# A kernel's prologue in another order: loads, weight halves, staging buffers, the norm's chain and who splits the weights

## What was changed

The first x is loaded before the first context; Wq is loaded and split by column halves (512 columns of all rows) in place of row halves; seven staging buffers take the place of four, three of them in the space of later x groups, whose loads wait until the chunks there have been split; the gates are loaded last, by another queue, and their tanh comes after the first iteration. The mean and variance come from one aggregating operation; GpSimd computes the power -0.5 of the variance, and one Newton step follows in place of three. GpSimd makes the low parts of chunks 1, 6 and 5, which VectorE made before, and splits in the first iteration stand ahead of the hidden layer's low part, not behind it. There are fewer of the transposes that keep TensorE busy at the start. The core of the diff:

```diff
 EPS = 1e-5
-NEWTON = 3
-LN_STEPS = 8 + 3 * NEWTON
-RSQRT_GUESS = 0x5F3759DF
+LN_STEPS = 9
+POW_STEP = 5
 WO_T = H * DH // P
...
 CHUNKS_A = ["wkv", "wq0", "wq1", "ff1_0", "ff2_0", "wo_0", "ff1_1", "ff1_2", "ff2_1", "wo_1", "ff1_3"]
-CHUNK_SLOT = {2: 7, 3: 8, 4: 10, 5: 9}
-LO_ON_POOL = (2, 4, 7, 8, 10, 9)
-HI_ORDER = (1, 2, 3, 4, 6, 5, 7, 8, 10, 9)
+CHUNK_SLOT = {0: 6, 1: 5, 2: 7, 3: 8, 4: 10, 5: 9}
+HI_SLOT = {0: 5, 1: 7, 2: 8, 3: 10, 4: 9}
+HI_ORDER = (1, 3, 2, 4, 6, 5, 7, 8, 10, 9)
 LO_PARTS = {1: 2, 2: 2, 4: 4}
-NSTAGE = 4
+CHUNK_BUFFER = (0, 1, 2, 3, 4, 5, 6, 1, 0, 2, 3)
+NSTAGE = 7
 NCA = len(CHUNKS_A)
...
             if n < NCA:
-                i = n % NSTAGE
-                return (stage[:, i, :] if i < 2 else spare[:, 0:1024] if i == 2 else slow_stage), i
+                i = CHUNK_BUFFER[n]
+                return (stage[:, i, :] if i < 2 else spare[:, 0:1024] if i == 2 else slow_stage if i == 3
+                        else xs_t[:, 1024 * (i - 2):1024 * (i - 1)]), i
             i = (3, 0, 1)[n - NCA]
...
             if c.startswith("wq"):
-                return src, wq[0][:, i, :], wq[1][:, i, :]
+                return [src.rearrange("p (k n) -> p k n", k=KT)] + [t[:, :, 512 * i:512 * i + 512] for t in wq]
             if c.startswith("ff1"):
...
             if name.startswith("wq"):
-                return [(s, Wq[i * P:(i + 1) * P, :])]
+                return [(s.rearrange("p (k n) -> p k n", k=KT),
+                         Wq.rearrange("(k p) n -> p k n", p=P)[:, :, 512 * i:512 * i + 512])]
             if name.startswith("ff1"):
...
+            def load_gates():
+                for i, v in enumerate((g_xattn, g_ffn)):
+                    sp.dma_start(gates_in[:, i:i + 1], v.rearrange("(a n) -> a n", a=1).broadcast_to((P, 1))
+                                 ).then_inc(gates_loaded, 16)
+
+            load_x(0)
             load_ctx(0)
-            load_x(0)
-            for n in range(5):
+            for n in (1, 0, 3, 2, 4):
                 load_chunk(n)
-            load_chunk(6)
             load_ctx(1)
             load_x(1)
-            load_chunk(5)
-            for n in range(7, NCA):
+            for n in (6, 5, 7, 8, 10, 9):
                 load_chunk(n)
             for g in range(2, NG):
+                if g % 2 == 0:
+                    split(sp, (4, 5, 6)[g // 2 - 1])
                 load_x(g)
+            load_gates()
...
             load_chunk(NCA)
+            split(sp, 7)
             split(sp, 8)
-            split(sp, 9)
             for g in range(1, NG - 1):
...
-                src, hi, lo = chunk_split(n)
+                parts = chunk_split(n)
                 pool.wait_ge(chunk_hi_done, HI_ORDER.index(n) + 1)
                 for i in range(4):
-                    src_i, hi_i, lo_i = [t[:, i] if len(t.shape) == 3 else t[:, 256 * i:256 * i + 256] for t in (src, hi, lo)]
+                    src_i, hi_i, lo_i = [t[:, i] if t.shape[1] == 4 else t[:, i % 2, 256 * (i // 2):256 * (i // 2) + 256]
+                                         for t in parts]
                     done = pool.tensor_tensor(lo_i, src_i, hi_i.bitcast(F32), ALU.subtract)
...
                         done.then_inc(chunk_split_done[n], 1)
+
+            def inverse_roots(call, lo, hi):
+
+                pool.wait_ge(ln_step, ln_base(call) + POW_STEP)
+                pool.tensor_tensor(ry[:, lo:hi], var[:, lo:hi], minus_half[:, lo:hi], ALU.pow).then_inc(ln_step, 1)
...
                                        ALU.mult).then_inc(probs_ready, 1)
+                    if s == 2:
+                        inverse_roots(g + 1, 4 if last else 0, 4 if first else 6)
+                    if first and s in CHUNK_SLOT:
+                        split_lo(CHUNK_SLOT[s])
...
                         expert_lo(s - 4)
-                    if first and s in CHUNK_SLOT:
-                        split_lo(CHUNK_SLOT[s])
                 if not last:
...
-            split_lo(2)
+            inverse_roots(0, 0, 4)
+            pool.wait_ge(ln_step, ln_base(0) + POW_STEP + 1)
+            pool.wait_ge(down_rows_in, 32)
+            pool.tensor_tensor(down_rows, down_rows, shared_rows, ALU.add).then_inc(down_sums_done, 1)
             pool.wait_ge(down_sums_done, 1)
             pool.dma_start(bias_copy[1], down_rows).then_inc(down_sums_stored, 16)
+            split_lo(1)
+            split_lo(2)
             split_lo(4)
...
             act.dma_start(rows[5:NROW, :], gate_w).then_inc(rows_in, 16)
-            for i, v in enumerate((g_xattn, g_ffn)):
-                act.dma_start(gates_in[:, i:i + 1], v.rearrange("(a n) -> a n", a=1).broadcast_to((P, 1))
-                              ).then_inc(gates_loaded, 16)
-
             def transposed_hi(name, g, first, last, dst):
...
                         probs_hi(u - 1, first and s == 1)
-                    if first and s == 1:
-                        split_hi(5)
-                    if first and s in CHUNK_SLOT:
-                        split_hi(CHUNK_SLOT[s])
+                    if first and s in HI_SLOT:
+                        split_hi(HI_SLOT[s])
                     if s < NU and not (first and s == 0):
...
             split_hi(1)
-            split_hi(2)
-            act.wait_ge(gates_loaded, 32)
-            act.activation(gates[:, :], gates_in[:, :], ACT.Tanh).then_inc(gates_done, 1)
-            transposed_hi("TXx", None, False, False, xnT[0])
-            split_hi(3)
             landed(act, 0)
...
                            ).then_inc(kv_hi_done, 1)
+            transposed_hi("TXx", None, False, False, xnT[0])
+            split_hi(3)
             transposed_hi("TXc", None, False, False, cnT[0])
             queries_hi(0, None, False, False)
+            split_hi(2)
             queries_hi(1, None, False, False)
...
             iteration(0, first=True)
+            act.wait_ge(gates_loaded, 32)
+            act.activation(gates[:, :], gates_in[:, :], ACT.Tanh).then_inc(gates_done, 1)
             act.sem_inc(row_copied, 1)
...
-                    dve.tensor_tensor(mean[:, c], bn[:, c, 1], bn[:, c, 4], ALU.add)
-                    dve.tensor_tensor(rt[:, c], bn[:, c, 1], bn[:, c, 4], ALU.subtract)
-                    done = dve.tensor_tensor(var[:, c], bn[:, c, 2], bn[:, c, 5], ALU.add)
+                    dve.memset(rt[:, c], 0.0)
+                    for i in range(lo, hi):
+                        done = dve.bn_aggr(moments[:, i, :], bn[:, i, :])
                 elif k == 4:
-                    done = dve.tensor_tensor(rt[:, c], rt[:, c], rt[:, c], ALU.mult)
-                elif k == 5:
-                    done = dve.scalar_tensor_tensor(var[:, c], rt[:, c], D / 4.0, var[:, c], ALU.mult, ALU.add)
-                elif k == 6:
-
-                    dve.tensor_scalar(mean[:, c], mean[:, c], 0.5, None, ALU.mult)
+
                     for at, a, b in ((slice(0, 2), 1.0, EPS), (slice(2, 4), 1.0 + EPS, EPS * EPS), (slice(4, 6), 1.0, EPS)):
                         if lo <= at.start < hi:
-                            done = dve.tensor_scalar(var[:, at], var[:, at], a / D, b, ALU.mult, ALU.add)
+                            done = dve.tensor_scalar(var[:, at], moments[:, at, 1], a, b, ALU.mult, ALU.add)
+                elif k == 6:
+                    done = dve.tensor_tensor(rt[:, c], ry[:, c], ry[:, c], ALU.mult)
                 elif k == 7:
-
-                    done = dve.tensor_scalar(ry[:, c].bitcast(I32), var[:, c].bitcast(I32), -0.5, float(RSQRT_GUESS),
-                                             ALU.mult, ALU.add)
-                elif k % 3 == 2:
-                    done = dve.tensor_tensor(rt[:, c], ry[:, c], ry[:, c], ALU.mult)
-                elif k % 3 == 0:
                     done = dve.scalar_tensor_tensor(rt[:, c], rt[:, c], -0.5, var[:, c], ALU.mult, ALU.mult)
...
-            def early_lo(n, part=0):
+            def early_lo(n):
                 src, hi, lo = chunk_split(n)
                 dve.wait_ge(chunk_hi_done, HI_ORDER.index(n) + 1)
-                if n == 1:
-                    src, hi, lo = [t[:, 512 * part:512 * part + 512] for t in (src, hi, lo)]
                 dve.tensor_tensor(lo, src, hi.bitcast(F32), ALU.subtract).then_inc(chunk_split_done[n], 1)
...
             dve.wait_ge(zeros_done, 1)
+            dve.wait_ge(x_in[0], 16)
+            for i, t in enumerate(x_tiles(0)):
+                done = dve.bn_stats(bn[:, 2 + i, :], t)
+            done.then_inc(ln_step, 1)
             dve.wait_ge(ctx_loaded, 16)
-            dve.wait_ge(x_in[0], 16)
-            for k in range(LN_STEPS):
+            for i in range(2):
+                done = dve.bn_stats(bn[:, i, :], ct[:, i, :])
+            done.then_inc(ln_step, 1)
+            for k in range(2, POW_STEP):
+                norm_step(0, k, 0, 4, 0, 0, None, None)
+            dve.wait_ge(cols_filled, 1)
+            dve.tensor_copy(cols[:, :, :], bank[0][:, 0:KT * NROW].rearrange("p (k n) -> p k n", k=KT)
+                            ).then_inc(cols_done, 1)
```

(52 more changed lines are left out.)

## The program it belongs to

```python
x = x + tanh(g_xattn[0]) * xattn(layernorm(x), ctx)   # 16 x 128 x 256
x = x + tanh(g_ffn[0]) * moe(layernorm(x))            # 8 experts, top 2, and a shared expert

def xattn(x, context):
    xn = layer_norm(x, ln_g, ln_b);  cn = layer_norm(context, cln_g, cln_b)
    q = heads(xn @ Wq) * scale                        # 16 heads of 64
    k, v = split(cn @ Wkv)                            # one head, shared by all
    out = merge(softmax(q @ k.T) @ v) @ Wo
    h, gate = split(xn @ Wff1)                        # 1024 each
    return out + silu(gate) * h @ Wff2
```

## Where the time went without the edit

| | before |
|---|---|
| median of 3 runs | 528.87 us (528.22 to 529.89) |
| span of the profiled execution | 526.1 us |
| PE busy | 496.2 us (94%) |
| DVE busy | 407.3 us (77%) |
| ACT busy | 327.4 us (62%) |
| POOL busy | 283.9 us (54%) |
| granted TensorE clock | 1.00 in every stretch looked at up to 190 us |

### Profiler output for the unedited kernel

One profiled execution on the slowest core, in us unless ns is written; L12 is line 12 of the kernel. 1 busy time (PEld: TensorE's weight loads), 2 busy tenths in 40 slices (PEclk: granted clock), 3 DMA queues, 4 the chain that ended last, 5 costly groups with the idle time before them and its releaser, 6 DMA issues.

```text
span 526.1 us, 13958 instructions
## 1 busy us (share of the span) xinstructions
PE 496.2 (94%) x4026; PEld 480.9 (91%) x4026; DVE 407.3 (77%) x1263; ACT 327.4 (62%) x1093; POOL 283.9 (54%) x325
## 2 busy tenths in 40 slices
PE   8789899999999999999999999999999999999980
PEld 7789899999999999999999999999998788999980
DVE  6887778688787878786887888787767898888860
ACT  3667556766675675667656756766585635777760
POOL 2638726454543654364545536553676343688883
PEclk9999999999999999999999999999999999999995
DMA  5660300111003010300110030004198986889863
GB/s 172 199 221 26 99 2 33 32 67 66 32 20 120 21 34 8 120 32 31 73 58 32 20 120 21 21 1 171 42 343 262 411 326 175 139 133 153 140 82 40
DMA packets 40214, 53.86 MB, mean 102 GB/s; under 512 B 4598, under 2 KB 34219, under 8 KB 39147
## 3 DMA queue, kind: packets, MB, share of 16 engines
q1 hardware_dynamic: 31856, 41.48, 23.8%
q0 software_dynamic: 8000, 11.86, 12.7%
q10 hardware_dynamic: 314, 0.01, 0.0%
HBM read 28.15 MB, written 25.21 MB: 101 GB/s over the span
## 4 chain that ended last, share of the span: by engine, by line
PE 60%; DVE 15%; DMA 9%; issue 6%; ACT 4%; POOL 2%; POOLq 1%; SPq 0%; DVEq 0%; ACTq 0%
PE bank L1599 11%; PE bank L1601 11%; PE bank L1600 11%; DMA out_x<-norm_probs,th 7%; PE bank L1683 4%; PE bank L1695 4%; PE bank L1788 4%; PE bank L1778 4%; PE bank L1699 3%; PE bank L1686 3%; PE bank L1793 2%; PE bank L1614 2%; DVE norm_probs L1039 2%; DMA spare<-in_L_xattn_Wq 2%; ACT norm_probs L843 2%
## 5 line engine op out<-in xcount | busy, mean ns | idle before, releaser
L636 POOL TENSOR_TENSOR norm_probs<-norm_probs,rden 128x512 f32<-128x512 f32 x64 | 67.4, 1053 | 103.6 <-DVE rden L1249 103.1
L1599 PE MATMUL bank<-acts,weights 128*128 128x256 f32 x384 | 109.4, 285 | 2.0 <-POOL weights L606 1.6
L1600 PE MATMUL bank<-acts,weights 128*128 128x256 f32 x384 | 108.0, 281 | 0.0
L1601 PE MATMUL bank<-acts,weights 128*128 128x256 f32 x384 | 107.7, 281 | 0.0
L843 ACT ACTIVATE norm_probs<-bank,nmax 128x128 f32<-128x128 f32 x256 | 90.4, 368 | 22.2 <-DVE nmax L1199 22.1
L641 POOL TENSOR_TENSOR acts<-uf,acts 128x256 fp32r<-128x256 f32 x64 | 47.5, 743 | 71.7 <-ACT acts L814 71.6
L1599 PEld LDWEIGHTS bank<-acts,weights 128*128 128x128 f32 x384 | 72.6, 189 | 2.9 <-issue 2.3
L1601 PEld LDWEIGHTS bank<-acts,weights 128*128 128x128 f32 x384 | 72.5, 189 | 0.0
L1600 PEld LDWEIGHTS bank<-acts,weights 128*128 128x128 f32 x384 | 72.3, 188 | 0.0
L752 POOL DMA_INDIRECT out_x<-norm_probs,th x39 | 60.8, 1558 | 20.6 <-DMA out_x<-norm_probs,th 11.1
L814 ACT ACTIVATE acts<-uf 128x256 fp32r<-128x256 f32 x64 | 26.8, 419 | 62.4 <-DVE uf L1189 62.2
(11 more groups left out here) (256 smaller groups left out, 1540.5 us busy)
## 6 DMA issues: line engine op xcount, KB each, us to landing
parked<-stage SPq DMA_DIRECT2D x12, 512.0 KB, 3.5
weights<-parked SPq DMA_DIRECT2D x6, 1024.0 KB, 10.7
slot_rows<-tf SPq DMA_DIRECT2D x8, 680.0 KB, 6.5
spare<-slot_rows SPq DMA_DIRECT2D x39, 136.0 KB
ct<-in_ctx SPq DMA_DIRECT2D x8, 256.0 KB, 2.7
xs<-in_x SPq DMA_DIRECT2D x8, 256.0 KB, 7.1
stage<-in_L_ffn_up_w SPq DMA_DIRECT2D x8, 256.0 KB, 2.8
stage<-in_L_ffn_down_w SPq DMA_DIRECT2D x8, 256.0 KB, 3.1
```

Source lines behind the costliest of these rows:

```text
L636: pool.tensor_tensor(pr[:, s % 2], pr[:, s % 2], rden[:, s % 2, :].unsqueeze(2).broadcast_to((P, 4, P)), ALU.mult).then_inc(probs_ready, 1)
L1599: pe.matmul(ps, wts[1], mov[0], start=first, stop=False, skip_group_check=True)
L1600: pe.matmul(ps, wts[0], mov[0], start=False, stop=False, skip_group_check=True)
L1601: return pe.matmul(ps, wts[0], mov[1], start=False, stop=last, skip_group_check=True)
```

## On the chip

Faster: a run takes 0.57% less time than it did.

The changed kernel takes 526.06 us (median of 4 runs, 525.50 to 526.39), against 528.55 us for the kernel before in 4 runs beside it (528.20 to 529.89). The ratio over the runs is 0.9943, with a 95% interval from 0.9928 to 0.9959 (the quotient of the two medians, 0.9953, lies inside it). It is faster by 2.5 us (528.55 - 526.06), where 4.6 us had been forecast.

What follows compares the result with a forecast made beforehand. TensorE was taken as the bound, 99% busy from about 60 us, so only earlier savings count: 528.87 - 2.2 (start) - 2.4 (first iteration) = 524.3 us, range 521.0 to 527.7 us.

Steps and rivals of the forecast that it cites:

- the sum: Whole kernel: 528.87 us less 2.2 us at the start and 2.4 us in the first iteration gives 524.3 us.
- The start, 2.2 us earlier: Prologue: the first queries, TensorE's first real matmuls, could begin near 12.3 us instead of 14.49 us, 2.2 us earlier.
- a shorter norm chain and a free ScalarE: Prologue: fewer norm steps bring its apply forward about 0.8 us; ScalarE's high part no longer waits behind the second Wq copy.
- The first iteration, 2.4 us: First iteration: earlier weights and less VectorE work recover most of 2.7 us lost, plus a little elsewhere: 2.4 us.
- VectorE's relief: First iteration: VectorE, 3.70 of 4.00 us busy in one stretch, loses three chunk splits and the Newton steps.
- The way to the other side: First iteration: GpSimd's two added splits could turn the gain into 2.3 us lost, 531.2 us; slower 0.07.
- The prediction's rival: First iteration: two GpSimd splits ahead of hidden-layer rests delay TensorE 3.44 us each, giving 531.2 us; slower 0.07.
- Shorter work on VectorE inside the loop: Loop, from about 60 us: TensorE is 99% busy, so shorter VectorE work there does not move the end.

## Review

### Why the time lay in the range though steps of the prediction failed

The time, 526.06 us, lies in the range forecast (521.0 to 527.7 us), and faster was right. That it lies there is in part luck, as steps that missed cancelled: of 2.2 us at the start 0.1 us came, the loop and the last iteration gave 1.8 us where nothing was forecast, and the expert phase took back 1.8 us for which the sum had no term. These figures are leads of the changed kernel over the kernel before, each read in one execution at VectorE's row maximum of the scores. That operation comes 64 times; the 1st and the 9th begin the first and second iteration, the 57th begins the last.

The main cause of the measured 2.5 us is one that the prediction counted in the first iteration only and dismissed in the loop, the short norm chain on VectorE in the iterations: with the 17 steps put back there and all else left as changed, the kernel took 0.9981 of the time of the kernel before (0.9960 to 1.0002), so that most of the gain was gone. From the 1st to the 64th row maximum the changed kernel's lead grows by 3.3 us (0.66 to 3.99); with the long chain back it shrinks by 0.1 us (0.78 to 0.67). Of the difference, 1.8 us lie in the first iteration, 1.2 us in the loop and 0.4 us in the last iteration. The time shows less of it, 2.0 us by the ratios. (In five of the ten runs of that kernel the mean granted clock was 0.980 or lower, against 0.977 to 0.987 as changed; the five at 0.984 to 0.986 have a median of 527.83 us where all ten have 529.13 us, so a part of the 2.0 us may be the clock's.)

- *The start, 2.2 us earlier.* It came 0.10 us earlier (14.39 us for 14.49 us) in the profiled execution. The step that failed is that a shorter norm chain and a free ScalarE bring the queries forward at once. VectorE waits 1.90 us in the middle of the chain for a copy whose source is loaded late; GpSimd's split of the first weights stretches the normalisation of the context to 1.55 us, where that of x takes 0.74 us; and TensorE, with 36 idle transposes in place of 64, runs the last 12 of them at 0.2 us each when the operands are already there. The profile shows a granted clock of 1.00 at that place, but with the old 64 transposes the same work comes 0.11 us apart, so the pace is that of the lower level. With the old number the queries start at 13.57 us, though their operands are ready no earlier (13.51 us for 13.53 us), and the time is 0.9919 of the kernel before, not 0.9943: some 1.3 us by the middle values, though the intervals touch. The late load is not the same in every execution either: in another with the same prologue it came 1.1 us sooner, and the queries started at 12.80 us, 1.7 us before those of the kernel before.
- *The slowing of VectorE beside GpSimd.* The Trainium skill, "SBUF — State Buffer", section "Who interferes with whom", says that a VectorE operation in a mode that uses both ports contends with GpSimd, and that whichever comes second is blocked for the whole of the other. The trace agrees in kind: 1.55 us for a pair of normalisations beside GpSimd's split, against 0.74 us for the like pair that ended soon after the split began, and 0.65 us for a small step that took 0.17 us in the prologue of the kernel before. That the ports are the cause was not tested by itself.
- *The first iteration, 2.4 us.* The lead grew there by 1.50 us from the first row maximum to the ninth, or by 2.06 us counted from the start of the queries (2.16 - 0.10). The sum was about right, but it is a net of larger parts. VectorE's relief was counted as one thing; the short norm is the good half of it (with the long chain back, three of its steps stand ahead of a row maximum there, and 1.70 us of lead are gone at the ninth), and the two chunk splits given to GpSimd are the bad half: with these put back on VectorE, the kernel took 0.9877 of the time of the kernel before (0.9826 to 0.9929).
- *The way to the other side.* The prediction's rival was that two more splits on GpSimd come onto TensorE's path at 3.44 us each. They did come onto it: TensorE waits 2.30 us for the hidden layer's low part, and in this execution runs at the lower clock after it. It was one wait of 2.30 us, not two of 3.44 us. With the splits moved behind the low part the time did not change (0.9947), and TensorE waits 1.5 us for the chunk itself and 0.7 us for the low part.
- *Shorter work on VectorE inside the loop, which was said not to move the end.* This step is wrong. TensorE was 99% busy in the loop, but the remaining per cent was in part VectorE's: the long chain ended just as TensorE needed the normalised rows, and a gap of 0.16 us came in each iteration, 1.0 us in six. The short chain took the gaps away, and the lead grew by 1.46 us through the loop, and by 1.29 to 1.42 us in the five other kernels with the short chain; with the long chain back it grew by 0.25 us. Of these 1.2 us the gaps are 1.0 us; where the rest came from was not seen.
- *After the loop.* The sum had no term for the expert phase, and 1.80 of the 3.99 us of lead were given back there. For 0.65 us of it the new power on GpSimd is shown to be the cause: it stands ahead of row scatters that VectorE then waits 1.44 us for, and with that one power taken away the wait is gone. The time did not show this (0.9949). The other 1.2 us lie mostly in two longer gaps between GpSimd's output scatters, which follow each other 1.86 us apart to the end of the kernel; what made the gaps long was not tested. The loss is not the same in every execution: seven kernels with the new prologue lose 1.1 to 4.3 us in this phase, most where the granted clock falls between 430 and 440 us. So a lead read at the last row maximum says little by itself of the time.

That the earlier loads and the buffers by themselves gain in the first iteration is argued, not shown: no run had them alone. What is shown is that the first iteration gains 3.18 us when neither the two splits on GpSimd nor a stretch at the low clock from 24 to 40 us spoils it, and 2.79 us with these splits on GpSimd at a full clock; and that TensorE's waits for chunk splits, 1.6 us (1.0 us of it at the first queries) and 0.9 us before, are gone as changed.

### What to carry to other kernels

A busy share of 99% does not say that other engines are free to be slow: look in one iteration for the gap that comes back, and for the chain that ends just there. Work moved off a full engine must be weighed by what it takes on the new one and by what already waits in that queue; here 1.2 us on VectorE became 2.8 us on GpSimd, and a power of 0.72 us, which itself waited 2.81 us for VectorE, held up the scatters behind it. Idle work that keeps TensorE at its full clock is part of the schedule, and when the start is rearranged its amount has to be set again. And a lead won early has to be followed to the end: here up to 4.3 us were given back in the last phase.

### What the runs showed of the hardware

Twenty idle transposes took less time than twelve: 2.35 us with TensorE kept busier from the start, 2.43 us without. The start is not the same in every execution: the changed kernel and the kernel that differs only in its last norm, with the same prologue, differ by 1.6 us at the first row maximum (0.66 and 2.26 us of lead), of which 1.3 us are there already when x is normalised (9.03 and 7.73 us), behind the late load. The Trainium skill, "TensorE: Matmul & The Clock Gate", section "What's actually happening", says that the clock gate follows how busy TensorE has been of late and passes half of the pulses when it has been idle; the runs agree, with 0.50 granted from 8 to 16 us where the transposes were left out, and 1.00 where all were kept.

A wait of TensorE costs more than its length when the clock falls with it: after the wait of 2.30 us the matmuls came 0.21 us apart for a while, and after the same wait in the kernel with the old transposes they did not. GpSimd's power took 1.05 us for 128x4 elements and 0.72 us for 128x2, so it is no small step beside VectorE's 0.16 us; here it takes the place of a chain. GpSimd's scatters of output rows took some 1.55 us each and mostly started 1.85 to 1.86 us apart in every kernel.
